# Quantised attention of an audio tower: the digit in bf16 lifted by 160, the ratio in 16 bits, a third scaling step on VectorE

## Chip, cores and metric

One Trainium2 chip, eight cores. Every core runs the whole program on its own share of the rows. The metric is the device time in microseconds of the slowest core.

## The reference, cut

The program is a tower of four attention and four feed-forward layers on 2 x 1024 tokens of width 192. The change lies in the last attention layer, an integer softmax with 12 heads. What it computes per row of scores:

```python
x_int = attn / scale; x_int = x_int - max(x_int)
x0_int = floor(-0.6931 / scale)
x_int = maximum(x_int, 30 * x0_int)
qq = floor(x_int / x0_int)                  # the "digit"
r = x_int - x0_int * qq
exp_int = maximum(floor((r * (r + b_int) + c_int) * 2.0 ** (30 - qq)), 0)
ratio = round(sum(exp_int) / maximum(exp_int, 1))
lf = floor(log2(ratio))
big = where(ratio - 2**lf >= 2**(lf - 1), lf + 1, lf)   # log2, rounded up from 1.5
weight = where(big >= 16, 0, 2.0 ** -big)
```

The weights then multiply the values.

## The kernel before, in words

Each engine has its own instruction queue, written out by hand in `attention3_heads`; the engines are ordered by semaphores alone. A core computes the scores of its 256 rows against 1024 keys for 12 heads, in 24 units (12 heads times 2 tiles of 128 rows), each unit a tile of 128 x 1024. Most tiles have two buffers, taken in turn by unit (`u % 2`).

A unit u goes through the engines like this:

- TensorE `scores(u)` (L1812) makes the scores in PSUM.
- VectorE `unit(u)` scales and rounds them to `n16` with the row maximum (L1889), makes small [P,1] values `near`, `lowest`, `peak` (L1892 to L1894), clips to `clipped_n` (L1898), makes `offset` and `bsq` (L1900, L1902), and writes `digit16` as 16-bit integer (L1907). In the trace `digit16` is called t_digit, as buffer numbers are left out.
- GpSimd `digits(u)` (L2001) copies `digit16` into `digit` in bf16; `powers(u)` (L2006) turns it into the bits of a power of two.
- TensorE `rest(u)` (L1822, L1823) forms clipped_n minus x0 times digit in PSUM with four matmuls; one PSUM buffer.
- ScalarE `squares(u)` (L1952) squares it with `bsq` as bias.
- VectorE `exponential(u)` (L1876) adds c, multiplies with the power, and sums. In VectorE's order it comes after `digit16` of unit u+1.
- ScalarE `ratios(u)` (L1958, L1959, L1962) takes logarithms and writes `ratio` as 32-bit integer. In ScalarE's loop it comes after `squares(u+1)`.
- GpSimd `wholes(u)` (L1995) turns the ratio into float, `exponents(u)` (L2015) takes the upper halves and makes the rounded exponent `big`. In GpSimd's loop the order is digits(u), powers(u), wholes(u-2), exponents(u-2).
- VectorE `weights_of(u)` (L1883) makes the weights; in VectorE's order it stands LAG = 4 units later, between `bsq` and `digit16`.
- TensorE `turn(u)` (L1830) transposes them, ScalarE `copy_turned(u)` (L1967) copies them out, TensorE `weigh(u)` (L1837) multiplies with the values.

The projections of queries, keys and values come before the loop and partly after unit 0. After the loop VectorE picks the core's own rows (L1941, L1943) and clips the output (L1946), while GpSimd goes on to split the next layer's weights into a high and a low part (L633, L635). `attention3_constants` makes the [P,1] constants during an earlier stage.

Of the kernel before, what the change touches and what calls it, by code (L numbers as in the profile page):

```python
# [14 lines left out]
ALU = mybir.AluOpType  # L15
# [30 lines left out]
SAME = (1.0, 0.0, ALU.mult, ALU.add)  # L46
# [1574 lines left out]
QMAX, QMIN = 127.0, -128.0  # L1621
ROUND = 12582912.0
V_SCALE = 2.0 ** 60
P_SCALE = 2.0 ** 111
EXP_C0, EXP_C1 = 0.35815147, 0.96963238


class Integer:


    def __init__(self, phase):
        sb = phase.sbuf
# [9 lines left out]
        self.low_near, self.inv_x0, self.minus_inv_x0 = (sb(n, [P, 1]) for n in ("low_near", "inv_x0", "minus_inv_x0"))  # L1642
        self.x0_ident = sb("x0_ident", [P, P], BF16)
        self.values = sb("values", [P, TILES, D], BF16)
        self.o = sb("o", [P, OWN_TILES, D], BF16)


def attention3_constants(phase, q, k, a):

    part = phase.part("s3_")  # L1650
    sb, sem = part.sbuf, part.semaphore
# [18 lines left out]
    def meanwhile(dve):  # L1670
# [66 lines left out]
def attention3_heads(phase, k, norm, q, spare):  # L1737
# [11 lines left out]
    square = sb("square", [P, 2, SEQ])  # L1749
    expo = sb("expo", [P, 2, SEQ])  # L1750
    log = sb("log", [P, SEQ])
    ratio = sb("ratio", [P, 2, SEQ], I32)
    whole = sb("whole", [P, 2, SEQ])
    digit16 = sb("digit16", [P, 2, SEQ], I16)
    big = sb("big", [P, 2, SEQ], I16)
    weights = sb("weights", [P, 2, SEQ], I16)
    weightsT = sb("weightsT", [P, 2, TPS, P], BF16)
# [13 lines left out]
    psQ, psV = banks(k, 4, 2), banks(k, 6, 2)  # L1771
    VALUE_PAIRS = TILES // 2

    LAG = 4
    names = ("own act_own scores_ready n_ready digit16_ready whole_ready digits_ready rest_ready square_ready power_ready exp_ready "
             "ratio_ready weights_ready turned copied weighed projected staged_ready clipped pool_turn big_ready queries_ready v_ready real_ready v_whole v_copied").split()
    s = {n: sem(n) for n in names}
    KEY_BLOCKS = SEQ // BLOCK
# [4 lines left out]
    def tensor(pe):  # L1783
# [31 lines left out]

        def rest(u):

            wait(pe, s["digits_ready"], u + 1)
            wait(pe, s["square_ready"], u)
            for blk in range(KEY_BLOCKS):  # L1820
                cols = slice(blk * BLOCK, (blk + 1) * BLOCK)
                pe.matmul(psR[:, blk, :], k.ident16[:, :], clipped_n[:, u % 2, cols], start=True, stop=False)  # L1822
                last = pe.matmul(psR[:, blk, :], q.x0_ident[:, :], digit[:, u % 2, cols], start=False, stop=True)  # L1823
            last.then_inc(s["rest_ready"], 1)
# [43 lines left out]
    def vector(dve):  # L1868
# [11 lines left out]
        def weights_of(u):  # L1880
            wait(dve, s["big_ready"], u + 1)
            wait(dve, s["turned"], u - 1)
            dve.tensor_scalar(weights[:, u % 2, :], big[:, u % 2, :], 0.0, -128.0, ALU.min, ALU.mult).then_inc(s["weights_ready"], 1)  # L1883

        def unit(u):
            c = slice(u, u + 1)
            wait(dve, s["scores_ready"], u + 1)

            dve.tensor_scalar(n16[:, :], psS[:, (u % 2) * 2:(u % 2) * 2 + 2, :].rearrange("p a b -> p (a b)"), q.fa[:, 0:1], QMIN,  # L1889
                              ALU.mult, ALU.max, accum_out=top[:, c]).then_inc(s["n_ready"], 1)  # L1890
            wait(dve, s["n_ready"], u + 1)
            own.step(dve.tensor_scalar(near[:, c], top[:, c], QMAX, ROUND, ALU.min, ALU.add))  # L1892
            dve.tensor_scalar(lowest[:, c], near[:, c], q.low_near[:, 0:1], QMIN, ALU.add, ALU.max)
            own.step(dve.tensor_scalar(peak[:, c], near[:, c], ROUND, None, ALU.subtract))  # L1894

            wait(dve, s["rest_ready"], u - 1)
            wait(dve, s["power_ready"], u - 1)
            dve.tensor_scalar(clipped_n[:, u % 2, :], n16[:, :], QMAX, lowest[:, c], ALU.min, ALU.max)  # L1898

            dve.tensor_scalar(offset[:, c], peak[:, c], q.minus_inv_x0[:, 0:1], -0.5 + 2.0 ** -10, ALU.mult, ALU.add)  # L1900
            wait(dve, s["square_ready"], u - 1)
            shifted = own.mark(dve.scalar_tensor_tensor(out=bsq[:, c], in0=peak[:, c], scalar=-1.0, in1=q.half_b[:, 0:1],  # L1902
                                                        op0=ALU.mult, op1=ALU.add))
# [44 lines left out]
    def scalar(act):  # L1948
# [6 lines left out]
        def ratios(u):  # L1955
            wait(act, s["exp_ready"], u + 1)
            wait(act, s["ratio_ready"], u)
            act.activation(logtotal[:, u:u + 1], total[:, u:u + 1], ACT.Ln)  # L1958
            act.activation(log[:, :], expo[:, u % 2, :], ACT.Ln).then_inc(s["act_own"], 1)  # L1959
            wait(act, s["act_own"], u + 1)  # L1960
            wait(act, s["whole_ready"], u - 1)
            act.activation(ratio[:, u % 2, :], log[:, :], ACT.Exp, bias=logtotal[:, u:u + 1], scale=-1.0).then_inc(s["ratio_ready"], 1)  # L1962

        def copy_turned(u):
# [23 lines left out]
        act.activation(staged[:, 0, 0:OWN_TILES * D], psO[:, 0:OWN_TILES * D], ACT.Copy, scale=q.fo[:, 0:1]).then_inc(s["staged_ready"], 1)  # L1988

    def gpsimd(pool):  # L1990
        def wholes(u):
            wait(pool, s["ratio_ready"], u + 1)
            wait(pool, s["big_ready"], u - 1)
            pool.sem_inc(s["pool_turn"], 1)
            pool.tensor_scalar(whole[:, u % 2, :], ratio[:, u % 2, :], *SAME).then_inc(s["whole_ready"], 1)  # L1995

        def digits(u):
            wait(pool, s["digit16_ready"], u + 1)
            wait(pool, s["rest_ready"], u - 1)
            pool.sem_inc(s["pool_turn"], 1)  # L2000
            pool.tensor_scalar(digit[:, u % 2, :], digit16[:, u % 2, :], *SAME).then_inc(s["digits_ready"], 1)  # L2001

        def powers(u):
            wait(pool, s["exp_ready"], u - 1)
            pool.sem_inc(s["pool_turn"], 1)
            pool.tensor_scalar(power[:, u % 2, :], digit16[:, u % 2, :], -2.0 ** 23, 157 * 2.0 ** 23, ALU.mult, ALU.add)\  # L2006
                .then_inc(s["power_ready"], 1)

        def exponents(u):
            wait(pool, s["whole_ready"], u + 1)  # L2010
            wait(pool, s["weights_ready"], u - 1)

            high = whole[:, u % 2, :].bitcast(I16).rearrange("p (n two) -> p n two", two=2)[:, :, 1]
# [249 lines left out]
```

## Time and profile before

| | |
|---|---|
| median of 3 runs | 1195.02 us (1194.99 to 1264.97) |
| span of the profiled execution, slowest core | 1193.0 us |
| spans of the eight cores | 1184.0 to 1193.0 us |
| busy, share of the span | TensorE 77%, VectorE 70%, ScalarE 41%, GpSimd 35% |
| stretch of the 24 units | from about 912 to 1084 us |
| granted TensorE clock, mean of the profiled core | 0.839 |

The profiled execution has no time of its own beside its span; 1195.02 - 1193.0 = 2.0 us is what the runs have around it. A busy share is a mean over many stages with different limits. In a row of the timeline the first number is the start in microseconds from the span's start, the second the time that the instruction took, waits for a port included; an idle time ahead of it stands in brackets with what ended it.

### The profile page before, as it was taken

How to read it: one execution, taken by the hardware profiler on the slowest of the kernel's cores; microseconds unless marked ns; L12 is line 12 of the kernel's file. 1: busy time of each engine (PE TensorE's matmuls, PEld its weight loads, DVE VectorE, ACT ScalarE, POOL GpSimd, SP SyncE). 2: the span in 40 equal slices, each digit the busy share in tenths (PEclk: the TensorE clock that was granted, in tenths of full speed). 3: DMA queues.
4: the chain of work that ended last, by engine and by line, in shares of the span. 5: the costliest groups of instructions: out<-in, count | busy, mean ns of one | idle time of the engine just before them, and what ended most of it. 6: DMA issues, size and time to landing. Idle time of an engine off the chain costs nothing. (4 is left out here: it accounts for less than half of the span.)

```text
span 1193.0 us, 13116 instructions; the slowest of 8 cores (1184.0 to 1193.0 us)
## 1 busy us (share of the span) xinstructions
PE 923.0 (77%) x4474; PEld 710.8 (60%) x4474; DVE 840.2 (70%) x1783; ACT 494.4 (41%) x727; POOL 417.5 (35%) x290
## 2 busy tenths in 40 slices
PE   4789898859889999696989698868956566653676
PEld 3556565538678878555778648747855133332676
DVE  5665666776767676515676583778985899966898
ACT  2265665734233323110423231443523577672443
POOL 1053444553223330022220030032302688873541
PEclk8788988978889999899999799978986655555879
DMA  2000000021111100310100300031002000002230
GB/s 72 15 1 9 9 1 9 3 99 54 54 41 39 45 1 1 94 58 3 35 1 1 109 1 1 1 82 31 23 1 93 1 1 1 1 1 61 86 140 27
DMA packets 18882, 38.85 MB, mean 33 GB/s; under 512 B 6304, under 2 KB 11552, under 8 KB 18816
## 3 DMA queue, kind: packets, MB, share of 16 engines
q1 hardware_dynamic: 18816, 38.01, 10.4%
q8 instruction: 36, 0.59, 0.2%
q14 instruction: 30, 0.25, 0.1%
HBM read 37.81 MB, written 0.20 MB: 32 GB/s over the span
## 5 line engine op out<-in xcount | busy, mean ns | idle before, releaser
L838 DVE TENSOR_TENSOR f_hid_low<-f_hid,f_hid_high 128x512 fp32r<-128x512 f32 (+1 forms) x158 | 139.8, 903 | 17.9 <-ACT f_hid_high L804 15.3
L776 PE MATMUL psum<-f_wb_split,f_hid_high 128*128 128x384 f32 x440 | 134.8, 371 | 10.1 <-DVE xn L871 7.9
L804 ACT ACTIVATE f_hid_high<-f_hid 128x512 fp32r<-128x512 f32 (+1 forms) x158 | 89.6, 567 | 94.0 <-DVE f_hid L827 90.3
L1297 POOL TENSOR_TENSOR a_expo_low<-a_expo,a_expo_high 128x1024 fp32r<-128x1024 f32 x36 | 86.5, 2405 | 105.6 <-ACT a_expo_high L1146 105.5
L827 DVE TENSOR_TENSOR f_hid<-f_silu,psum 128x512 f32<-128x512 f32 x78 | 53.5, 686 | 93.9 <-ACT f_silu L796 93.8
L778 PE MATMUL psum<-f_wb_split,f_hid_low 128*128 128x192 f32 x440 | 112.4, 256 | 0.0
L314 PE MATMUL psum<-x_high,f_wa_high 128*128 128x512 f32 x188 | 80.5, 428 | 24.3 <-DVE f_hid L827 22.1
L776 PEld LDWEIGHTS psum<-f_wb_split,f_hid_high 128*128 128x128 f32 x440 | 85.9, 195 | 15.9 <-issue 13.1
L796 ACT ACTIVATE f_silu<-psum 128x512 f32<-128x512 f32 x78 | 46.6, 597 | 112.9 <-PE psum L314 112.7
L778 PEld LDWEIGHTS psum<-f_wb_split,f_hid_low 128*128 128x128 f32 x440 | 86.9, 197 | 1.6
L323 POOL TENSOR_TENSOR n_rstd<-n_variance,minus_half 128x4 f32<-128x4 f32 x12 | 13.0, 1082 | 196.5 <-DVE n_variance L408 107.0
L314 PE MATMUL psum<-x_high,f_wa_low 128*128 128x512 f32 x188 | 78.2, 416 | 0.0
L314 PE MATMUL psum<-x_low,f_wa_high 128*128 128x512 f32 x188 | 78.0, 415 | 0.0
L871 DVE SCALAR_TENSOR_TENSOR h<-psum,f_weight,h 128x192 f32<-128x192 f32 x208 | 74.9, 411 | 4.1 <-PE psum L778 1.5
L314 PE MATMUL psum<-x_tail,f_wa_high 128*128 128x512 f32 x188 | 77.6, 413 | 0.0
L314 PE MATMUL psum<-x_tail,f_wa_low 128*128 128x512 f32 x188 | 77.2, 411 | 0.0
L799 ACT ACTIVATE f_hid<-psum,f_ba 128x256 f32<-128x256 f32 (+1 forms) x80 | 44.0, 550 | 75.0 <-PE psum L314 42.6
L519 PE MATMUL psum<-ident,xn 128*128 128x128 f32 x42 | 17.4, 418 | 70.0 <-ACT f_n_twice L560 31.3
L1822 PE MATMUL psum<-t_clipped_n,ident 128*128 128x512 bf16 x48 | 27.5, 572 | 55.8 <-POOL t_digit L2001 55.8
L1237 DVE TENSOR_REDUCE a_tops<-psum 128x1 f32<-128x512 f32 x96 | 61.7, 685 | 8.2 <-PE psum L1010 7.6
L648 POOL TENSOR_SCALAR f_wb_split<-f_w_wb 128x576 fp32r<-128x576 f32 (+1 forms) x21 | 13.1, 623 | 151.3 <-PE psum L778 150.1
L1146 ACT ACTIVATE a_expo_high<-a_expo 128x1024 fp32r<-128x1024 f32 x48 | 50.5, 1054 | 24.9 <-PE psum L1040 24.3
(375 smaller groups left out, 2501.6 us busy)
## 6 DMA issues: line engine op xcount, KB each, us to landing
f_w_wa<-in_f_in SPq DMA_DIRECT2D x21, 768.0 KB, 5.3
f_w_wb<-in_f_out SPq DMA_DIRECT2D x8, 576.0 KB, 5.8
f_w_wb<-in_f_out SPq DMA_DIRECT2D x13, 288.0 KB, 2.9
f_w_wa<-in_f_in SPq DMA_DIRECT2D x8, 256.0 KB, 3.1
po_pairs<-in_x SPq DMA_DIRECT2D x2, 768.0 KB, 7.1
f_w_wb<-in_f_out SPq DMA_DIRECT2D x8, 192.0 KB, 3.2
a_wqk<-in_a_wqk SPq DMA_DIRECT2D x6, 192.0 KB, 2.7
g_w_wa<-in_g_in SPq DMA_DIRECT2D x1, 768.0 KB, 6.2
```

What stands on the lines that cost most here:

```text
L314: last = pe.matmul(out, w[:, chunk, cols], x[:, columns], start=(n == 0), stop=(n == len(passes) - 1))
L776: pe.matmul(psD[:, s % OUT_SLOTS * tpb + t, 0:2 * D], hid_high[:, s % 2, f, cols], wb_split[:, e2, f].rearrange("p a b -> p (a b)"), start ...
L778: last = pe.matmul(psD[:, s % OUT_SLOTS * tpb + t, 0:D], hid_low[:, s % 2, f, cols], wb_split[:, e2, f, 0, :], start=False, stop=(f == chu ...
L796: act.activation(silu[:, n % 2, :], psA[:, 2 * (n % 2), 0:block], ACT.Silu).then_inc(silu_ready, 1)
L799: act.activation(hid[:, n % HID_SLOTS, :], psA[:, n % 4, 0:block], ACT.Gelu, bias=ba[:, e, f:f + 1]).then_inc(chunk_ready, 1)
L804: act.activation(hid_high[:, s % 2, f, :], hid[:, n % HID_SLOTS, :], ACT.Copy).then_inc(high_ready, 1)
L827: dve.tensor_tensor(hid[:, n % HID_SLOTS, :], silu[:, n % 2, :], psA[:, 2 * (n % 2) + 1, 0:block], ALU.mult).then_inc(chunk_ready, 1)
L838: dve.tensor_tensor(hid_low[:, s % 2, f, :], hid[:, slot, :], hid_high[:, s % 2, f, :].bitcast(F32), ALU.subtract).then_inc(hidden, 1)
L871: last = dve.scalar_tensor_tensor(out=target[:, tile, :], in0=part, scalar=weight[:, e2, tile:tile + 1], in1=target[:, tile, :], op0=ALU.m ...
L1146: act.activation(expo_high[:, kt % SLOTS, :], expo[:, kt % SLOTS, :], ACT.Copy).then_inc(s["high_ready"], 1)
L1237: dve.tensor_reduce(tops[:, blk, t:t + 1], psN[:, blk, :], AXX, ALU.max).then_inc(s["top_ready"], 1)
L1297: pool.tensor_tensor(expo_low[:, kt % SLOTS, :], expo[:, kt % SLOTS, :], expo_high[:, kt % SLOTS, :].bitcast(F32), ALU.subtract).then_inc( ...
```

## The change

- `digit16` and `digits` go. VectorE writes `digit` in bf16 at once, lifted by 160: `offset` carries the 160, and `bsq` takes it out again through a new constant `square_base` = 160 x0 + half_b. `bsq` becomes an operation with one tensor input.
- `powers` reads `digit`, with a constant that takes the 160 out.
- `ratio` is 16-bit unsigned integer. `wholes` on GpSimd goes; a new VectorE operation `thirds_of` scales the ratio by about 4/3 into bf16, so that the exponent field already rounds, and `exponents` reads its bits as 16-bit integers side by side.
- In `unit(u)` `weights_of(u - LAG)` moves between `near` and `lowest`, and `thirds_of(u - 2)` stands between `peak` and `clipped_n`. LAG goes from 4 to 3.
- GpSimd's loop is left with powers(u) and exponents(u-2).

```diff
+DIGIT_BASE = 160.0
+THIRDS = 4.0 / 3.0 * (1.0 - 2.0 ** -9) * (1.0 + 8e-6)
...
+        own.step(dve.tensor_scalar(q.square_base[:, :], q.x0[:, :], DIGIT_BASE, q.half_b[:, 0:1], ALU.mult, ALU.add))
...
-    ratio = sb("ratio", [P, 2, SEQ], I32)
-    whole = sb("whole", [P, 2, SEQ])
-    digit16 = sb("digit16", [P, 2, SEQ], I16)
+    ratio = sb("ratio", [P, 2, SEQ], U16)
+    thirds = sb("thirds", [P, 2, SEQ], BF16)
...
-    LAG = 4
+    LAG = 3
...
         def rest(u):
-            wait(pe, s["digits_ready"], u + 1)
+            wait(pe, s["digit_ready"], u + 1)
             wait(pe, s["square_ready"], u)
...
+        def thirds_of(u):
+            wait(dve, s["ratio_ready"], u + 1)
+            wait(dve, s["big_ready"], u - 1)
+            dve.tensor_scalar(thirds[:, u % 2, :], ratio[:, u % 2, :], THIRDS, 0.0, ALU.mult, ALU.add).then_inc(s["thirds_ready"], 1)
+
         def unit(u):
...
-            own.step(dve.tensor_scalar(near[:, c], top[:, c], QMAX, ROUND, ALU.min, ALU.add))
+            near_made = own.mark(dve.tensor_scalar(near[:, c], top[:, c], QMAX, ROUND, ALU.min, ALU.add))
+            if u >= LAG:
+                weights_of(u - LAG)
+            own.await_step(near_made)
             dve.tensor_scalar(lowest[:, c], near[:, c], q.low_near[:, 0:1], QMIN, ALU.add, ALU.max)
-            own.step(dve.tensor_scalar(peak[:, c], near[:, c], ROUND, None, ALU.subtract))
+            peak_made = own.mark(dve.tensor_scalar(peak[:, c], near[:, c], ROUND, None, ALU.subtract))
+            if u >= 2:
+                thirds_of(u - 2)
+            own.await_step(peak_made)
...
-            dve.tensor_scalar(offset[:, c], peak[:, c], q.minus_inv_x0[:, 0:1], -0.5 + 2.0 ** -10, ALU.mult, ALU.add)
+            dve.tensor_scalar(offset[:, c], peak[:, c], q.minus_inv_x0[:, 0:1], DIGIT_BASE - 0.5 + 2.0 ** -10, ALU.mult, ALU.add)
             wait(dve, s["square_ready"], u - 1)
-            shifted = own.mark(dve.scalar_tensor_tensor(out=bsq[:, c], in0=peak[:, c], scalar=-1.0, in1=q.half_b[:, 0:1],
-                                                        op0=ALU.mult, op1=ALU.add))
-            if u >= LAG:
-                weights_of(u - LAG)
+            shifted = own.mark(dve.tensor_scalar(bsq[:, c], peak[:, c], -1.0, q.square_base[:, 0:1], ALU.mult, ALU.add))
             own.await_step(shifted)
-            dve.tensor_scalar(digit16[:, u % 2, :], clipped_n[:, u % 2, :], q.inv_x0[:, 0:1], offset[:, c], ALU.mult, ALU.add)\
-               .then_inc(s["digit16_ready"], 1)
+            dve.tensor_scalar(digit[:, u % 2, :], clipped_n[:, u % 2, :], q.inv_x0[:, 0:1], offset[:, c], ALU.mult, ALU.add)\
+               .then_inc(s["digit_ready"], 1)
...
         for u in range(UNITS - LAG, UNITS):
+            if u >= UNITS - 2:
+                thirds_of(u)
             weights_of(u)
...
-            wait(act, s["whole_ready"], u - 1)
+            wait(act, s["thirds_ready"], u - 1)
             act.activation(ratio[:, u % 2, :], log[:, :], ACT.Exp, bias=logtotal[:, u:u + 1], scale=-1.0).then_inc(s["ratio_ready"], 1)
...
         def powers(u):
+            wait(pool, s["digit_ready"], u + 1)
             wait(pool, s["exp_ready"], u - 1)
...
         for u in range(UNITS):
-            digits(u)
             powers(u)
...
-            if u >= 2:
-                wholes(u - 2)
             if u >= 2:
                 exponents(u - 2)
```

## Rows read from the trace of the kernel before

**Rows 1.** The page, first part: busy us, share of the span, instructions.

```profile
PE 923.0 (77%) x4474; PEld 710.8 (60%) x4474; DVE 840.2 (70%) x1783; ACT 494.4 (41%) x727; POOL 417.5 (35%) x290
```

**Rows 2.** Busy times by stretch: columns in the first line; loop of the units.

```profile
core 2: us, PE busy (x) PEld busy (x) DVE busy (x) ACT busy (x) POOL busy (x), PEclk, DMA share, GB/s
...
942.00:1060.00 118.00, 71.55 (x414) 34.91 (x414) 115.74 (x241) 81.19 (x97) 100.65 (x81) 0.57 0.00 1
```

**Rows 3.** The chain that ended last, its first piece after 880 us.

```profile
1092.62 0.33 SPq L378
```

**Rows 4.** Timeline of VectorE over one unit: start, duration, engine, line, operation.

```profile
987.18 1.28 DVE L1907 TENSOR_SCALAR t_digit<-t_clipped_n,i_inv_x,t_offset 128x1024 int16<-128x1024 bf16 x1
988.38 1.26 DVE L1876 SCALAR_TENSOR_TENSOR t_expo<-t_square,i_c,t_power 128x1024 f32<-128x1024 f32 x1
...
989.58 1.27 DVE L1889 TENSOR_SCALAR_CACHE_REDUCE t_n<-psum,i_fa 128x1024 int16<-128x1024 f32 x1
...
991.39 0.56 DVE L1898 TENSOR_SCALAR t_clipped_n<-t_n,t_lowest 128x1024 bf16<-128x1024 int16 x1
...
991.99 0.86 DVE L1902 SCALAR_TENSOR_TENSOR t_bsq<-t_peak,i_half_b 128x1 f32<-128x1 f32 x1
992.78 0.41 DVE L1883 TENSOR_SCALAR t_weights<-t_big 128x1024 int16<-128x1024 int16 x1
993.11 1.28 DVE L1907 TENSOR_SCALAR t_digit<-t_clipped_n,i_inv_x,t_offset 128x1024 int16<-128x1024 bf16 x1
```

**Rows 5.** Timeline of GpSimd in the same unit.

```profile
988.67 1.88 POOL L2001 TENSOR_SCALAR t_digit<-t_digit 128x1024 bf16<-128x1024 int16 x1 [0.50 <-DVE t_digit L1907]
990.63 1.05 POOL L2006 TENSOR_SCALAR t_power<-t_digit 128x1024 int32<-128x1024 int16 x1
991.76 1.10 POOL L1995 TENSOR_SCALAR t_whole<-t_ratio 128x1024 f32<-128x1024 int32 x1
993.07 1.05 POOL L2015 TENSOR_SCALAR t_big<-t_whole 128x1024 int16<-128x1024 int16 x1 [0.21 <-POOL t_whole L1995]
```

**Rows 6.** Timelines of TensorE and ScalarE in the same unit.

```profile
990.61 0.61 PE L1822 MATMUL psum<-t_clipped_n,ident 128*128 128x512 bf16 x1 [2.67 <-POOL t_digit L2001]
...
992.53 1.11 ACT L1952 ACTIVATE t_square<-psum,t_bsq 128x1024 f32<-128x1024 f32 x1 [2.33 <-PE psum L1823]
...
994.72 1.15 ACT L1962 ACTIVATE t_ratio<-t_log,t_logtotal 128x1024 int32<-128x1024 f32 x1
995.77 1.00 ACT L1967 ACTIVATE t_weightsT<-psum 128x1024 bf16<-128x1024 bf16 x1
```

**Rows 7.** The same two steps in a unit with the higher clock.

```profile
1032.23 0.39 PE L1822 MATMUL psum<-t_clipped_n,ident 128*128 128x512 bf16 x1 [2.20 <-POOL t_digit L2001]
...
1033.30 1.11 ACT L1952 ACTIVATE t_square<-psum,t_bsq 128x1024 f32<-128x1024 f32 x1 [0.84 <-PE psum L1823]
```

**Rows 8.** Timeline before and in unit 1, while GpSimd is idle.

```profile
926.44 0.29 DVE L1916 TENSOR_SCALAR t_keys<-t_staged 128x512 bf16<-128x512 int16 x1 [0.53 <-ACT t_staged L1974]
...
926.79 0.60 PE L1812 MATMUL psum<-t_keys,t_queries 16*128 16x512 bf16 x2 [1.11 <-DVE t_keys L1916]
...
929.25 0.49 DVE L1898 TENSOR_SCALAR t_clipped_n<-t_n,t_lowest 128x1024 bf16<-128x1024 int16 x1
929.65 0.21 DVE L1900 TENSOR_SCALAR t_offset<-t_peak,i_minus_inv_x 128x1 f32<-128x1 f32 x1
929.78 0.15 DVE L1902 SCALAR_TENSOR_TENSOR t_bsq<-t_peak,i_half_b 128x1 f32<-128x1 f32 x1
929.96 0.55 DVE L1907 TENSOR_SCALAR t_digit<-t_clipped_n,i_inv_x,t_offset 128x1024 int16<-128x1024 bf16 x1
```

**Rows 9.** Timeline of the last unit, from its digit to the output clip.

```profile
1058.47 1.28 DVE L1907 TENSOR_SCALAR t_digit<-t_clipped_n,i_inv_x,t_offset 128x1024 int16<-128x1024 bf16 x1
...
1069.13 1.15 ACT L1962 ACTIVATE t_ratio<-t_log,t_logtotal 128x1024 int32<-128x1024 f32 x1
...
1071.76 1.05 POOL L2015 TENSOR_SCALAR t_big<-t_whole 128x1024 int16<-128x1024 int16 x1 [0.22 <-POOL t_whole L1995]
...
1084.13 0.26 DVE L1946 TENSOR_SCALAR i_o<-t_staged 128x384 bf16<-128x384 int16 x1
```

More of the change, by code:

```diff
@@ L21 @@
 I32 = mybir.dt.int32
+U16 = mybir.dt.uint16
 F32R = mybir.dt.float32r
@@ L1641, in __init__ @@
         self.fa, self.fo, self.x0, self.half_b, self.c = (sb(n, [P, 1]) for n in ("fa", "fo", "x0", "half_b", "c"))
-        self.low_near, self.inv_x0, self.minus_inv_x0 = (sb(n, [P, 1]) for n in ("low_near", "inv_x0", "minus_inv_x0"))
+        self.low_near, self.inv_x0, self.minus_inv_x0, self.square_base = (
+            sb(n, [P, 1]) for n in ("low_near", "inv_x0", "minus_inv_x0", "square_base"))
         self.x0_ident = sb("x0_ident", [P, P], BF16)
@@ L1772, in attention3_heads @@
     VALUE_PAIRS = TILES // 2
-    LAG = 4
-    names = ("own act_own scores_ready n_ready digit16_ready whole_ready digits_ready rest_ready square_ready power_ready exp_ready "
+    LAG = 3
+    names = ("own act_own scores_ready n_ready digit_ready thirds_ready rest_ready square_ready power_ready exp_ready "
              "ratio_ready weights_ready turned copied weighed projected staged_ready clipped pool_turn big_ready queries_ready v_ready real_ready v_whole v_copied").split()
@@ L1891, in unit @@
             wait(dve, s["n_ready"], u + 1)
-            own.step(dve.tensor_scalar(near[:, c], top[:, c], QMAX, ROUND, ALU.min, ALU.add))
+            near_made = own.mark(dve.tensor_scalar(near[:, c], top[:, c], QMAX, ROUND, ALU.min, ALU.add))
+            if u >= LAG:
+                weights_of(u - LAG)
+            own.await_step(near_made)
             dve.tensor_scalar(lowest[:, c], near[:, c], q.low_near[:, 0:1], QMIN, ALU.add, ALU.max)
-            own.step(dve.tensor_scalar(peak[:, c], near[:, c], ROUND, None, ALU.subtract))
+            peak_made = own.mark(dve.tensor_scalar(peak[:, c], near[:, c], ROUND, None, ALU.subtract))
+            if u >= 2:
+                thirds_of(u - 2)
+            own.await_step(peak_made)
             wait(dve, s["rest_ready"], u - 1)
             wait(dve, s["power_ready"], u - 1)
-            dve.tensor_scalar(clipped_n[:, u % 2, :], n16[:, :], QMAX, lowest[:, c], ALU.min, ALU.max)
-            dve.tensor_scalar(offset[:, c], peak[:, c], q.minus_inv_x0[:, 0:1], -0.5 + 2.0 ** -10, ALU.mult, ALU.add)
+            clipped_made = own.mark(dve.tensor_scalar(clipped_n[:, u % 2, :], n16[:, :], QMAX, lowest[:, c], ALU.min, ALU.max))
+            dve.tensor_scalar(offset[:, c], peak[:, c], q.minus_inv_x0[:, 0:1], DIGIT_BASE - 0.5 + 2.0 ** -10, ALU.mult, ALU.add)
             wait(dve, s["square_ready"], u - 1)
-            shifted = own.mark(dve.scalar_tensor_tensor(out=bsq[:, c], in0=peak[:, c], scalar=-1.0, in1=q.half_b[:, 0:1],
-                                                        op0=ALU.mult, op1=ALU.add))
-            if u >= LAG:
-                weights_of(u - LAG)
+            shifted = own.mark(dve.tensor_scalar(bsq[:, c], peak[:, c], -1.0, q.square_base[:, 0:1], ALU.mult, ALU.add))
             own.await_step(shifted)
-            dve.tensor_scalar(digit16[:, u % 2, :], clipped_n[:, u % 2, :], q.inv_x0[:, 0:1], offset[:, c], ALU.mult, ALU.add)\
-               .then_inc(s["digit16_ready"], 1)
+            dve.tensor_scalar(digit[:, u % 2, :], clipped_n[:, u % 2, :], q.inv_x0[:, 0:1], offset[:, c], ALU.mult, ALU.add)\
+               .then_inc(s["digit_ready"], 1)
             if u >= 1:
@@ L1990, in gpsimd @@
     def gpsimd(pool):
[L1991 to L2001, printed above, removed]
         def powers(u):
+            wait(pool, s["digit_ready"], u + 1)
             wait(pool, s["exp_ready"], u - 1)
             pool.sem_inc(s["pool_turn"], 1)
-            pool.tensor_scalar(power[:, u % 2, :], digit16[:, u % 2, :], -2.0 ** 23, 157 * 2.0 ** 23, ALU.mult, ALU.add)\
+            pool.tensor_scalar(power[:, u % 2, :], digit[:, u % 2, :], -2.0 ** 23, (157.0 + DIGIT_BASE) * 2.0 ** 23, ALU.mult, ALU.add)\
                 .then_inc(s["power_ready"], 1)
         def exponents(u):
-            wait(pool, s["whole_ready"], u + 1)
+            wait(pool, s["thirds_ready"], u + 1)
             wait(pool, s["weights_ready"], u - 1)
-            high = whole[:, u % 2, :].bitcast(I16).rearrange("p (n two) -> p n two", two=2)[:, :, 1]
             pool.sem_inc(s["pool_turn"], 1)
-            pool.tensor_scalar(big[:, u % 2, :], high, 1.0 / 128, 2.0 ** -9 - 127 - 16, ALU.mult, ALU.add).then_inc(s["big_ready"], 1)
+            pool.tensor_scalar(big[:, u % 2, :], thirds[:, u % 2, :].bitcast(I16), 1.0 / 128, 2.0 ** -8 - 0.5 - 127 - 16, ALU.mult, ALU.add)\
+                .then_inc(s["big_ready"], 1)
         def values(n):
@@ L2029, in gpsimd @@
             if u >= 2:
-                wholes(u - 2)
-            if u >= 2:
                 exponents(u - 2)
         for u in (UNITS - 2, UNITS - 1):
-            wholes(u)
             exponents(u)
```

## The prediction

> **What bounds the kernel now.** I read the page's busy times first, because they name no bound by themselves: no engine is busy for more than 77% of the span [rows 1]. The change lies in one stage, so I asked next for the busy times by stretch. In the 118 us where the attention units run one after another VectorE is busy for 115.74 us, GpSimd for 100.65, ScalarE for 81 and TensorE for 72 [rows 2]. VectorE therefore sets the pace there, and the granted clock is 0.57, mostly the lower of its two levels, 1.2 GHz. The chain that ended last is followed back only to the first DMA issue after this stage, at 1092.62 us [rows 3]. The phase boundary stands ahead of it, so I let a shift of the stage's end pass on whole.
>
> The timeline of VectorE shows why it is full. One unit goes from the start of t_digit at 987.18 to the next at 993.11, 5.93 us without a gap [rows 4]. But not all of that is work. In the first units, where GpSimd was idle, t_bsq takes 0.15 us and t_digit 0.55 [rows 8]. In the full loop they take 0.86 and 1.28 [rows 4]. GpSimd's rows say what they lie against: t_digit starts at 993.11, just behind GpSimd's t_big of 993.07, and ends about 0.27 us after it; t_bsq ends with t_whole, at 992.86; GpSimd's own t_digit, begun behind VectorE's t_expo, stretches from 1.05 us (the length of its other operations) to 1.88 [rows 4, 5]. So 0.71 + 0.73 us of VectorE's unit is blocking by GpSimd.
>
> The mean over the loop is what I sum against: t_digit of unit 1 starts at 929.96 [rows 8], that of unit 23 at 1058.47 [rows 9], so 22 periods last 128.51 us, 5.84 each.
>
> **The change, part by part.**
>
> GpSimd. Copying the digit (1.88 us) and turning the ratio into float (1.10) go [rows 5]. What stays is t_power and t_big, 1.05 each. t_power now reads bf16: the 1024-wide operations of GpSimd that aren't blocked all take 1.05 to 1.10, whatever their types, so I take 1.05, with the blocked 1.88 as the upper end and no gain below. Either is hidden: GpSimd has over 3 us free in each unit.
>
> VectorE. t_bsq becomes an operation with one tensor input, 0.15 us as in [rows 8], and no longer waits. t_digit is written as bf16 and is unblocked: 0.55. A new wide operation comes, t_thirds, 16-bit integer to bf16. Its nearest row is t_weights, also 16 bits in and out with constants: 0.41 long, 0.33 to the next start [rows 4]. That is the lower end too; the upper end is a 1024-wide operation that runs at the slow rate, t_n with 1.27 [rows 4]. I take 0.33, as t_clipped_n, which also makes bf16 from 16-bit integers, takes 0.40 to 0.49 unblocked [rows 8]. The extra small operation in the constants is one [P,1] step of about 0.2 us [rows 8], nothing if the other engines' work covers it; I add 0.2.
>
> ScalarE. t_ratio is written as 16 bits instead of 32. It takes 1.15; the shortest 1024-wide row that writes 16 bits is t_weightsT with 1.00 [rows 6]. I keep 1.15 and hold 1.00 for the low side; no ScalarE row of this width is longer.
>
> The order. Here lies the point of this forecast. Before, t_ratio of unit u-2 was read by GpSimd after the digit of unit u, so nobody on VectorE waited for it. Now VectorE itself reads it: thirds_of(u-2) stands in unit u ahead of t_clipped_n and t_digit of unit u. ScalarE makes t_ratio(u-2) only after t_square(u-1), because its loop runs squares(u-1), then ratios(u-2). And t_square(u-1) needs TensorE's rest(u-1), which needs t_digit(u-1). So from one digit to the next there is now a closed round through three engines. Queued behind the waiting t_thirds are t_clipped_n, t_offset, t_bsq, t_digit and then t_expo; TensorE's rest and through it ScalarE wait for them.
>
> The round, from the start of one t_digit to the next:
> - t_digit 0.55 [rows 8];
> - VectorE to TensorE 0.06: t_keys ends at 926.73, the matmul on it starts at 926.79 [rows 8];
> - the four matmuls of rest, from the first to the start of t_square: 990.61 to 992.53, 1.92 at the lower clock level [rows 6];
> - t_square, the small logarithm, t_log and t_ratio: 992.53 to 995.87 (994.72 + 1.15), 3.34 [rows 6];
> - ScalarE to VectorE, taken as the same 0.06;
> - t_thirds 0.33, t_clipped_n 0.40, t_offset 0.13, t_bsq 0.18, each start to start [rows 4, 8].
>
> Sum: 6.97 us. VectorE's own queue is shorter. After the digit, t_expo and t_n take 1.20 + 1.27 and the small t_near about 0.18 of the 0.54 us that three small operations fill up to t_clipped_n [rows 4]. Then comes t_weights, which now waits for a t_big that GpSimd makes in the same period. GpSimd's operation behind t_expo ends 2.17 us after t_expo's start (990.55 against 988.38), the next 1.05 + 0.08 later, at 3.30 [rows 4, 5]. So VectorE is through with t_weights at 0.55 + 3.36 + 0.33 = 4.24 and, after two more small operations, stands at t_thirds at 4.60, while t_ratio is there at 5.93. It waits 1.3 us in each unit, and the port blocks that went were cover that no longer matters.
>
> Loop: 22 x 6.97 = 153.3, less 128.5, is +24.8 us.
>
> Tail. After the last digit the chain shortens. From the digit's start to the first matmul it was 3.43 us (987.18 to 990.61) and becomes 0.61: -2.82 [rows 4, 6]. From the end of the last t_ratio (1069.13 + 1.15 = 1070.28) to the end of the last t_big (1072.81) it was 2.53 [rows 9]; now 0.06 + 0.41 for t_thirds, 0.21 from VectorE to GpSimd (988.46 to 988.67 [rows 4, 5]) and 1.05 make 1.73: -0.80. What follows the last t_big, up to the output clip at 1084.13 [rows 9], hangs on GpSimd's next work and isn't touched. With LAG 3 one transpose copy less is left for the end; it isn't on that path.
>
> Sum: +24.8 - 3.6 + 0.2 = +21.4 us. The profiled execution has a span of 1193.0, the runs a median of 1195.0, so 2.0 us lie around the span. The span becomes 1214.4 and the time 1216.4 us, 1.8% slower.
>
> **The clock in that sum.** Of the 22 units after the first, 17 have 1.92 or 1.93 us in the matmul term, five 1.07 to 1.79; the shortest goes from 1032.23 to 1033.30 [rows 7]. Their mean is 1.80. TensorE will have the same work in a longer period, so I take the lower level throughout; with the mean the period is 6.85 and the time 1213.8. With 1.00 for t_ratio it is 3.3 us lower again. Own range of this case: 1210 to 1221.
>
> **The rivals.**
>
> A. VectorE stays the bound and the blocks removed pay off: not slower. This decides if t_ratio is there when VectorE reaches t_thirds, that is if the round is no longer than VectorE's queue. That queue is 1.20 + 1.81 + 0.33 + 0.33 + 0.40 + 0.13 + 0.18 + 0.55 = 4.93, plus 0.71 of waiting for t_big, 5.64 us. 22 x 5.64 - 128.5 - 3.6 + 0.2 = -7.8, so 1187 us. For it speak the blocks of [rows 4, 5]; against it that the round would have to lose 1.3 us, more than its whole clock-dependent part can give. The Trainium skill's page "SBUF — State Buffer", section "Who interferes with whom", states that VectorE and GpSimd share a pair of ports which one of them holds for a whole instruction while the other is blocked; the rows agree (0.71 and 0.73 us a unit). By that rule alone, with two operations fewer on GpSimd, the time would be this case's.
>
> B. The round binds, but TensorE gets its high level, 2.4 GHz, throughout: 1.07 instead of 1.92, a period of 6.12. 22 x 6.12 - 128.5 = +6.1, the tail -3.6 - 0.9, +0.2: 1196.9 us, no change. Some units before do run so [rows 7]; but the stage's mean of 0.57 speaks against it [rows 2].
>
> C. t_thirds doesn't run fast on unsigned 16-bit integers: 1.27 instead of 0.41, which adds 0.86 to every round. 22 x 7.83 - 128.5 = +43.8, the tail -2.8, +0.2: 1236 us, 3.4% slower. No row reads unsigned integers; those with signed ones are fast [rows 4, 8].
>
> **How the numbers follow.** The round at the lower clock gets 0.72, A 0.08, B 0.08, C 0.12. The forecast is the first case, 1216.4 us. The range takes it with B, 1196 to 1222, and leaves A and C out, 0.20. Two per cent, about what a measurement of this kernel tells from no change, is 1218.9: C and the upper part of the first case (0.13) lie above it, slower 0.25. Below 1171 lies hardly anything, 0.02. The rest, 0.73, is within 2%.
>
> **What would show it.** Right: starts of t_digit 6.8 to 7.0 us apart; VectorE idle ahead of t_thirds for about 1.3 us a unit, some 29 us in all, released by ScalarE's t_ratio; t_bsq near 0.15, t_digit near 0.55; GpSimd with two long rows a unit, some 1.9 and 1.05 us, instead of four; the last t_big 10.7 us after the last digit's start instead of 14.3. Wrong: no idle time ahead of t_thirds with a period below 5.9 (A); a matmul term near 1.1 (B); t_thirds at 1.2 us or more (C); or a wait for t_big at t_weights longer than the one at t_thirds.

## The result, and the profile after

The changed kernel takes 1222.82 us in the median of 5 runs (1219.15 to 1284.67), the kernel before 1195.46 beside it (1194.99 to 1264.97). The ratio is 1.0172, with a 95% interval of 1.0099 to 1.0245: slower, though by more or less than 2% it leaves open. The medians lie 27.4 us apart, the interval is worth 12 to 29 us. The upper ends of both ranges are executions in which the cores of one die ran at a lower clock; the ratios here and below leave those out, as do the figures given for one run.

The page of the changed kernel, its span and its first part (busy us, share, instructions):

```profile
span 1220.5 us, 13067 instructions; the slowest of 8 cores (1206.5 to 1220.5 us)
...
PE 933.6 (76%) x4474; PEld 723.5 (59%) x4474; DVE 820.0 (67%) x1808; ACT 494.4 (41%) x727; POOL 370.7 (30%) x242
```

Beside [rows 1], VectorE and GpSimd together are busy for 67 us less (an operation blocked at the ports counts as busy), and the span is 27.5 us longer. So the loss isn't work of these two engines. The stretch of the units says where it lies (windows view, columns as in [rows 2]):

```profile
942.00:1060.00 118.00, 63.98 (x350) 30.10 (x350) 80.82 (x220) 69.36 (x83) 49.75 (x34) 0.54 0.00 1
```

VectorE was busy for 115.74 of these 118 us and is now busy for 80.82; no engine is full any more. The view of waits names what VectorE waits for in that stretch (engine, line, releaser: us in total, times, longest us):

```profile
DVE t_thirds L1892 <- ACT t_ratio L1976: 23.7, 16, 1.5
DVE t_weights L1887 <- POOL t_big L2016: 11.2, 17, 0.7
```

The same view of the kernel before holds one wait of VectorE:

```profile
DVE t_clipped_n L1898 <- DVE t_peak L1894: 0.2, 1, 0.2
```

Over all 24 units the waits at t_thirds add up to 35.0 us (the view of the tile t_thirds: idle time of its engine ahead of it, times):

```profile
  ACT t_ratio L1976: 35.0, 24
```

One unit of VectorE, to be read beside [rows 4]:

```profile
991.58 0.55 DVE L1919 TENSOR_SCALAR t_digit<-t_clipped_n,i_inv_x,t_offset 128x1024 bf16<-128x1024 bf16 x1
992.04 1.28 DVE L1880 SCALAR_TENSOR_TENSOR t_expo<-t_square,i_c,t_power 128x1024 f32<-128x1024 f32 x1
993.24 1.28 DVE L1898 TENSOR_SCALAR_CACHE_REDUCE t_n<-psum,i_fa 128x1024 int16<-128x1024 f32 x1
...
995.38 0.43 DVE L1887 TENSOR_SCALAR t_weights<-t_big 128x1024 int16<-128x1024 int16 x1 [0.66 <-POOL t_big L2016]
...
997.47 0.43 DVE L1892 TENSOR_SCALAR t_thirds<-t_ratio 128x1024 bf16<-128x1024 uint16 x1 [1.48 <-ACT t_ratio L1976]
997.81 0.48 DVE L1913 TENSOR_SCALAR t_clipped_n<-t_n,t_lowest 128x1024 bf16<-128x1024 int16 x1
998.20 0.21 DVE L1915 TENSOR_SCALAR t_offset<-t_peak,i_minus_inv_x 128x1 f32<-128x1 f32 x1
998.33 0.20 DVE L1917 TENSOR_SCALAR t_bsq<-t_peak,i_square_base 128x1 f32<-128x1 f32 x1
998.57 0.55 DVE L1919 TENSOR_SCALAR t_digit<-t_clipped_n,i_inv_x,t_offset 128x1024 bf16<-128x1024 bf16 x1
```

From digit to digit it is 6.99 us. The blocks of [rows 4] are gone (t_digit 0.55 for 1.28, t_bsq 0.20 for 0.86), and two waits stand in their place. TensorE and ScalarE in the same unit close the round, as in [rows 6]:

```profile
992.18 0.61 PE L1826 MATMUL psum<-t_clipped_n,ident 128*128 128x512 bf16 x1 [3.09 <-DVE t_digit L1919]
...
994.10 1.12 ACT L1966 ACTIVATE t_square<-psum,t_bsq 128x1024 f32<-128x1024 f32 x1 [2.75 <-PE psum L1827]
...
996.29 1.15 ACT L1976 ACTIVATE t_ratio<-t_log,t_logtotal 128x1024 uint16<-128x1024 f32 x1
```

Each step begins when the one before ends: digit to 992.13, matmul at 992.18, square at 994.10, ratio to 997.44, thirds at 997.47. TensorE idles 3.09 us ahead of the matmul and ScalarE 2.75 ahead of the square. VectorE, TensorE and ScalarE wait for each other in turn.

### The profile page after: what moved, and what is told of

Read it like the earlier page. It is cut to its first block and busy times, and to the rows that moved or that the text cites. A ratio compares the mean times of both kernels' runs of the same rounds, so it can differ in the third digit from the quotient of the medians.

```text
span 1220.5 us, 13067 instructions; the slowest of 8 cores (1206.5 to 1220.5 us)
## 1 busy us (share of the span) xinstructions
PE 933.6 (76%) x4474; PEld 723.5 (59%) x4474; DVE 820.0 (67%) x1808; ACT 494.4 (41%) x727; POOL 370.7 (30%) x242
## 5 line engine op out<-in xcount | busy, mean ns | idle before, releaser
L839 DVE TENSOR_TENSOR f_hid_low<-f_hid,f_hid_high 128x512 fp32r<-128x512 f32 (+1 forms) x158 | 135.6, 875 | 23.0 <-ACT f_hid_high L805 20.7
L777 PE MATMUL psum<-f_wb_split,f_hid_high 128*128 128x384 f32 x440 | 138.2, 380 | 6.8 <-DVE xn L872 4.5
L777 PEld LDWEIGHTS psum<-f_wb_split,f_hid_high 128*128 128x128 f32 x440 | 89.4, 203 | 10.5 <-issue 8.6
L779 PEld LDWEIGHTS psum<-f_wb_split,f_hid_low 128*128 128x128 f32 x440 | 90.6, 206 | 1.7
L2009 POOL TENSOR_SCALAR t_power<-t_digit 128x1024 int32<-128x1024 bf16 x24 | 44.3, 1848 | 115.2 <-DVE t_digit L1919 115.2
L1826 PEld LDWEIGHTS psum<-t_clipped_n,ident 128*128 128x128 bf16 x48 | 6.1, 126 | 99.4 <-DVE t_digit L1919 92.6
```

Source lines behind the costliest of these rows:

```text
L777: pe.matmul(psD[:, s % OUT_SLOTS * tpb + t, 0:2 * D], hid_high[:, s % 2, f, cols], wb_split[:, e2, f].rearrange("p a b -> p (a b)"), start ...
L779: last = pe.matmul(psD[:, s % OUT_SLOTS * tpb + t, 0:D], hid_low[:, s % 2, f, cols], wb_split[:, e2, f, 0, :], start=False, stop=(f == chu ...
L839: dve.tensor_tensor(hid_low[:, s % 2, f, :], hid[:, slot, :], hid_high[:, s % 2, f, :].bitcast(F32), ALU.subtract).then_inc(hidden, 1)
L2009: pool.tensor_scalar(power[:, u % 2, :], digit[:, u % 2, :], -2.0 ** 23, (157.0 + DIGIT_BASE) * 2.0 ** 23, ALU.mult, ALU.add)\
```

## The experiments

The theory: the round digit, rest, square, ratio, thirds, digit sets the period, because VectorE reads the ratio of unit u-2 ahead of the digit of unit u, while ScalarE makes that ratio only after the square of unit u-1. The rivals: VectorE's queue sets it (with its waits for GpSimd), the longer queue of ScalarE as such does, or the lifted digit is what costs.

**after_again**: the changed kernel unaltered, for its time and its stage once more.

> The changed kernel once more, unaltered, beside the kernel before on one chip. The theory of the round (digit, rest, square, ratio, thirds, next digit) expects 21 to 22 us over before, a ratio near 1.018, with all of it between the first digit and the output clip (191.2 us instead of 169.4) and nothing in the stages ahead. The rival, that the change also slows something outside this stage, expects a ratio of 1.022 or more and a first digit some 3.5 us later in the mean over the cores, as the first profile had it.

Measured: 1218.48 us (1216.99 to 1220.40) against 1195.47, a ratio of 1.020 (1.0173 to 1.0227), +23.0 us. The interval holds the ratios that both theories expected, so the profile has to decide. From the first digit to the output clip the stage takes 191.2 to 191.4 us on the eight cores, as in the first profile (191.2 to 191.5); before it took 169.3 to 169.5 on seven cores and 170.3 on the eighth. Core 0 of the kernel before and then of this run (tile views; behind the durations the first and last start):

```profile
L1907 DVE TENSOR_SCALAR t_digit<-t_clipped_n,i_inv_x,t_offset x24: 545/1278/1281, 915.5 to 1059.3; 128x1024 int16<-128x1024 bf16 x24
L1946 DVE TENSOR_SCALAR i_o<-t_staged x1: 259/259/259, 1084.9 to 1084.9; 128x384 bf16<-128x384 int16 x1
```

```profile
L1919 DVE TENSOR_SCALAR t_digit<-t_clipped_n,i_inv_x,t_offset x24: 545/545/546, 910.3 to 1079.6; 128x1024 bf16<-128x1024 bf16 x24
L1960 DVE TENSOR_SCALAR i_o<-t_staged x1: 260/260/260, 1101.6 to 1101.6; 128x384 bf16<-128x384 int16 x1
```

So some 21.8 us lie in this stage, in both profiles (21 on the one core). Most of what the first measurement has beyond that (27.4 in all) doesn't come back: its first digits started on average 3.5 us later than before (915.3 for 911.8), in the second profile no later. Over the ten profiles of this case these means lie between 908.6 and 915.3, though the kernels differ ahead of this stage by one small constant at most; so I take the 3.5 us for scatter of the stages ahead, which differ from one execution to the next; the 2 us left over were not traced.

**ratio_first**: ScalarE makes the ratio of the unit before ahead of the square, so that the ratio no longer hangs on the newest digit. No other line changes.

```diff
         for u in range(UNITS):
-            squares(u)
             if u >= 1:
                 ratios(u - 1)
+            squares(u)
```

> In ScalarE's loop ratios(u-1) is put ahead of squares(u); nothing else is altered. The round then loses rest and square: thirds_of(u-2) needs only expo(u-2), a logarithm and an exponential after it. Round theory: the wait ahead of t_thirds goes from 1.5 us a unit to 0.1 or less, the period from 6.99 to about 5.5 us (VectorE's own queue with its wait for t_big), the time falls by some 33 us to about 1187, under the kernel before. Rival, VectorE's queue or the shared ports set the 7 us: the period stays near 7.

Measured: 1182.51 us, 0.9891 (0.9860 to 0.9921) of before. VectorE of this kernel:

```profile
987.91 0.55 DVE L1919 TENSOR_SCALAR t_digit<-t_clipped_n,i_inv_x,t_offset 128x1024 bf16<-128x1024 bf16 x1
...
991.71 0.43 DVE L1887 TENSOR_SCALAR t_weights<-t_big 128x1024 int16<-128x1024 int16 x1 [0.66 <-POOL t_big L2016]
992.24 0.42 DVE L1892 TENSOR_SCALAR t_thirds<-t_ratio 128x1024 bf16<-128x1024 uint16 x1
...
993.33 0.55 DVE L1919 TENSOR_SCALAR t_digit<-t_clipped_n,i_inv_x,t_offset 128x1024 bf16<-128x1024 bf16 x1
```

The period is 5.42 us and the wait at t_thirds is gone. The same instructions on every engine, two steps exchanged in one queue, are worth 36 us against after_again (33 were expected). The wait for t_big stays, 0.66 us a unit; it was there all along and now counts.

**weights_twice**: VectorE makes the weights a second time into a tile that nobody reads, so its queue ahead of t_thirds is longer.

```diff
             wait(dve, s["turned"], u - 1)
+            dve.tensor_scalar(unused[:, :], big[:, u % 2, :], 0.0, -128.0, ALU.min, ALU.mult)
             dve.tensor_scalar(weights[:, u % 2, :], big[:, u % 2, :], 0.0, -128.0, ALU.min, ALU.mult).then_inc(s["weights_ready"], 1)
```

> VectorE makes the weights of every unit twice (the first time into a tile that nobody reads), 0.35 us more work a unit in front of t_thirds. Round theory: it fits into the 1.5 us that VectorE waits there, the period stays 6.99 and the wait falls to about 1.1. Rival, VectorE is the bound: 21 units times 0.35 are 7 us more, the period 7.34.

Measured, in one run: 1222.08 us, and from the first digit to the last 169.3 to 169.5 us on the eight cores, where the changed kernel has 169.1 to 169.4. The period stays at 6.99 us. VectorE of this kernel:

```profile
986.95 0.43 DVE L1888 TENSOR_SCALAR t_unused<-t_big 128x1024 int16<-128x1024 int16 x1 [0.66 <-POOL t_big L2018]
...
989.04 0.43 DVE L1894 TENSOR_SCALAR t_thirds<-t_ratio 128x1024 bf16<-128x1024 uint16 x1 [1.15 <-ACT t_ratio L1978]
```

The added operation is taken out of the wait at t_thirds, 1.15 us for 1.48, and costs nothing in the loop. A kernel bound by VectorE would have become 0.33 us a unit slower.

**log_twice**: ScalarE takes the wide logarithm twice, the first time into a tile that nobody reads. Its queue has room: it idles 2.75 us in a unit.

```diff
             act.activation(logtotal[:, u:u + 1], total[:, u:u + 1], ACT.Ln)
+            act.activation(unused[:, :], expo[:, u % 2, :], ACT.Ln)
             act.activation(log[:, :], expo[:, u % 2, :], ACT.Ln).then_inc(s["act_own"], 1)
```

> ScalarE takes the logarithm of every unit twice (the first time into a tile that nobody reads), 1.07 us more a unit, though it is idle for 2.75 us in each. Round theory: the logarithm lies on the round, so the period grows by 1.07 to about 8.06 and the time by 24 us to about 1243. Rival, the round isn't what binds: no change, the extra work goes into ScalarE's idle time.

Measured, in one run: 1239.18 us. VectorE of this kernel first, then ScalarE:

```profile
988.22 0.55 DVE L1920 TENSOR_SCALAR t_digit<-t_clipped_n,i_inv_x,t_offset 128x1024 bf16<-128x1024 bf16 x1
...
995.05 0.43 DVE L1893 TENSOR_SCALAR t_thirds<-t_ratio 128x1024 bf16<-128x1024 uint16 x1 [2.42 <-ACT t_ratio L1978]
...
996.15 0.55 DVE L1920 TENSOR_SCALAR t_digit<-t_clipped_n,i_inv_x,t_offset 128x1024 bf16<-128x1024 bf16 x1
```

```profile
991.85 1.05 ACT L1974 ACTIVATE t_unused<-t_expo 128x1024 f32<-128x1024 f32 x1
992.79 1.04 ACT L1975 ACTIVATE t_log<-t_expo 128x1024 f32<-128x1024 f32 x1
993.87 1.15 ACT L1978 ACTIVATE t_ratio<-t_log,t_logtotal 128x1024 uint16<-128x1024 f32 x1
...
998.68 1.11 ACT L1967 ACTIVATE t_square<-psum,t_bsq 128x1024 f32<-128x1024 f32 x1 [2.75 <-PE psum L1828]
```

ScalarE still idles 2.75 us ahead of the square, and yet the period grows to 7.93 by just the 0.94 us from the first logarithm to the second; VectorE's wait grows by as much, from 1.48 to 2.42. An engine with room sets the period when its instructions lie on a round. The time is 4 us under the expected 1243. From the first digit to the output clip the stage takes 213.9 us, 22.6 more than in the changed kernel, where I had expected 24, having taken 1.07 for the step; the rest of the 4 us, in a single run, was not traced.

**thirds_later**: the other way out. VectorE and GpSimd take the ratio one unit later; LAG goes back to 4 and the tail takes the three last units.

```diff
-    LAG = 3
+    LAG = 4
...
-            if u >= 2:
-                thirds_of(u - 2)
+            if u >= 3:
+                thirds_of(u - 3)
...
-            if u >= 2:
-                exponents(u - 2)
-        for u in (UNITS - 2, UNITS - 1):
+            if u >= 3:
+                exponents(u - 3)
+        for u in (UNITS - 3, UNITS - 2, UNITS - 1):
             exponents(u)
```

> thirds_of and exponents are taken one unit later (u-3 instead of u-2) and LAG is 4; ScalarE's order is that of the changed kernel. Round theory: the round now has two periods for its 7 us, the wait ahead of t_thirds goes, and VectorE's queue with its wait for t_big sets 5.4 us, as where ScalarE's order was turned; time about 1182. Rival, it was ScalarE's order itself (square ahead of ratio) that cost the time: the period stays above 6.

Measured: 1179.69 us, 0.9868 (0.9816 to 0.9920) of before, a period of 5.42 us. Two edits on different engines, each of which opens the round, come to the same period: what is left over is VectorE's queue with its wait for t_big (VectorE of this kernel):

```profile
986.14 0.55 DVE L1919 TENSOR_SCALAR t_digit<-t_clipped_n,i_inv_x,t_offset 128x1024 bf16<-128x1024 bf16 x1
...
989.94 0.43 DVE L1887 TENSOR_SCALAR t_weights<-t_big 128x1024 int16<-128x1024 int16 x1 [0.66 <-POOL t_big L2016]
...
990.46 0.41 DVE L1892 TENSOR_SCALAR t_thirds<-t_ratio 128x1024 bf16<-128x1024 uint16 x1
...
991.55 0.55 DVE L1919 TENSOR_SCALAR t_digit<-t_clipped_n,i_inv_x,t_offset 128x1024 bf16<-128x1024 bf16 x1
```

**later_and_ordered**: thirds_later, and VectorE's small operations stand together right behind t_n, so that t_weights comes later, and t_thirds between t_clipped_n and t_digit.

```diff
-            near_made = own.mark(dve.tensor_scalar(near[:, c], top[:, c], QMAX, ROUND, ALU.min, ALU.add))
+            own.step(dve.tensor_scalar(near[:, c], top[:, c], QMAX, ROUND, ALU.min, ALU.add))
+            dve.tensor_scalar(lowest[:, c], near[:, c], q.low_near[:, 0:1], QMIN, ALU.add, ALU.max)
+            own.step(dve.tensor_scalar(peak[:, c], near[:, c], ROUND, None, ALU.subtract))
+            dve.tensor_scalar(offset[:, c], peak[:, c], q.minus_inv_x0[:, 0:1], DIGIT_BASE - 0.5 + 2.0 ** -10, ALU.mult, ALU.add)
+            wait(dve, s["square_ready"], u - 1)
+            dve.tensor_scalar(bsq[:, c], peak[:, c], -1.0, q.square_base[:, 0:1], ALU.mult, ALU.add)
             if u >= LAG:
                 weights_of(u - LAG)
-            own.await_step(near_made)
...
             clipped_made = own.mark(dve.tensor_scalar(clipped_n[:, u % 2, :], n16[:, :], QMAX, lowest[:, c], ALU.min, ALU.max))
...
+            if u >= 3:
+                thirds_of(u - 3)
+            own.await_step(clipped_made)
```

> As thirds_later, and in VectorE's unit all small operations (near, lowest, peak, offset, bsq) come right behind t_n, then weights, clipped, thirds, digit. While VectorE does t_n from PSUM and the small ones it needs no port that GpSimd holds, so t_power and t_big should lie wholly against them. Expected: no wait for t_big (0.66 us a unit before), period near 4.95, time about 1172, a ratio near 0.98. Rival, the wait for t_big turns into a block of t_weights at the port: the period stays near 5.4, time 1182.

Measured: 1169.90 us in the median of 5 runs, 0.9789 (0.9758 to 0.9820) of before. It beats both kernels. VectorE first, then GpSimd:

```profile
984.79 0.54 DVE L1915 TENSOR_SCALAR t_digit<-t_clipped_n,i_inv_x,t_offset 128x1024 bf16<-128x1024 bf16 x1
...
988.40 0.20 DVE L1906 TENSOR_SCALAR t_bsq<-t_peak,i_square_base 128x1 f32<-128x1 f32 x1
988.59 0.43 DVE L1887 TENSOR_SCALAR t_weights<-t_big 128x1024 int16<-128x1024 int16 x1
...
989.66 0.54 DVE L1915 TENSOR_SCALAR t_digit<-t_clipped_n,i_inv_x,t_offset 128x1024 bf16<-128x1024 bf16 x1
```

```profile
985.54 1.88 POOL L2005 TENSOR_SCALAR t_power<-t_digit 128x1024 int32<-128x1024 bf16 x1 [1.86 <-DVE t_digit L1915]
987.51 1.04 POOL L2012 TENSOR_SCALAR t_big<-t_thirds 128x1024 int16<-128x1024 int16 x1
```

The period is 4.87 us with no wait in the round and no block on VectorE: t_big ends at 988.55 and t_weights, which reads it, starts at 988.59. The small operations fill the time in which t_weights had waited. VectorE sets the pace again, with its own work alone.

**digit_alone**: the kernel before, with the first half of the change only: the digit in bf16, lifted, bsq with one tensor input, GpSimd without its copy. Ratio, weights, order and LAG stay as before.

```diff
-            dve.tensor_scalar(digit16[:, u % 2, :], clipped_n[:, u % 2, :], q.inv_x0[:, 0:1], offset[:, c], ALU.mult, ALU.add)\
-               .then_inc(s["digit16_ready"], 1)
+            dve.tensor_scalar(digit[:, u % 2, :], clipped_n[:, u % 2, :], q.inv_x0[:, 0:1], offset[:, c], ALU.mult, ALU.add)\
+               .then_inc(s["digit_ready"], 1)
...
         for u in range(UNITS):
-            digits(u)
             powers(u)
```

> The kernel before with only the first half of the change: the digit in bf16 straight from VectorE, bsq with one tensor input; ratio as 32 bits, wholes and exponents on GpSimd, LAG 4, order as before. No wait of VectorE for ScalarE exists here. Round theory: this half is a gain. GpSimd has three operations left, of which two still block VectorE's fast operations; period 5.3 to 5.4, time about 1182. Rival, the half with the digit is what made the change slower: over 1195.

Measured: 1177.96 us, 0.9856 (0.9823 to 0.9888) of before; a period of 5.21. VectorE, then GpSimd:

```profile
988.34 1.10 DVE L1885 TENSOR_SCALAR t_weights<-t_big 128x1024 int16<-128x1024 int16 x1
989.36 0.53 DVE L1908 TENSOR_SCALAR t_digit<-t_clipped_n,i_inv_x,t_offset 128x1024 bf16<-128x1024 bf16 x1
```

```profile
988.11 1.04 POOL L2011 TENSOR_SCALAR t_big<-t_whole 128x1024 int16<-128x1024 int16 x1 [0.21 <-POOL t_whole L1996]
```

I had expected 5.3 to 5.4 and two blocks left. One of the two blocks of a unit is gone (t_bsq takes 0.20 us in every unit); the other has moved from t_digit to t_weights, which ends 0.29 us behind t_big (988.34 + 1.10 against 988.11 + 1.04). The Trainium skill's page "SBUF — State Buffer", section "Who interferes with whom", states that, between GpSimd and a VectorE operation in a fast mode that uses the shared ports too, these ports go for a whole instruction to the engine that issues first and that the other blocks fully; this pair of rows agrees. So the digit's half of the change is a gain of 1.4% by itself, and the loss belongs to the ratio's half.

**ratio_alone**: the changed kernel, with the digit again as 16-bit integer that GpSimd copies into bf16.

```diff
-            dve.tensor_scalar(digit[:, u % 2, :], clipped_n[:, u % 2, :], q.inv_x0[:, 0:1], offset[:, c], ALU.mult, ALU.add)\
-               .then_inc(s["digit_ready"], 1)
+            dve.tensor_scalar(digit16[:, u % 2, :], clipped_n[:, u % 2, :], q.inv_x0[:, 0:1], offset[:, c], ALU.mult, ALU.add)\
+               .then_inc(s["digit16_ready"], 1)
...
         for u in range(UNITS):
+            digits(u)
             powers(u)
```

> The other half alone: thirds on VectorE with the order and LAG of the changed kernel, but the digit still written as 16-bit integer and copied by GpSimd. The round then holds the way over GpSimd too: 3.43 us from the digit's start to the first matmul instead of 0.6. Round theory: period 6.99 + 2.8 = 9.8 us, time about 1280. Rival, VectorE's queue sets the pace: under 7 us a unit, about 1220 or less.

Measured, in one run: 1266.71 us, 71.5 more than the 1195.21 of before beside it; a period of 9.09. VectorE, GpSimd and TensorE of one unit:

```profile
987.75 0.55 DVE L1920 TENSOR_SCALAR t_digit<-t_clipped_n,i_inv_x,t_offset 128x1024 int16<-128x1024 bf16 x1
...
996.84 0.55 DVE L1920 TENSOR_SCALAR t_digit<-t_clipped_n,i_inv_x,t_offset 128x1024 int16<-128x1024 bf16 x1
```

```profile
988.51 1.88 POOL L2010 TENSOR_SCALAR t_digit<-t_digit 128x1024 bf16<-128x1024 int16 x1 [4.97 <-DVE t_digit L1920]
```

```profile
990.44 0.61 PE L1827 MATMUL psum<-t_clipped_n,ident 128*128 128x512 bf16 x1 [5.26 <-POOL t_digit L2010]
```

The copy now lies on the round: 2.69 us from digit to matmul (987.75 to 990.44) instead of 0.60, which is the whole difference between 9.09 and 6.99. I had expected 3.43, the 2.83 more that stand in [rows 4, 6]; but there the digit itself was blocked behind t_big, and here GpSimd is long idle when it starts.

So each half was tried alone, and they don't add: the digit's half gains 17 us by itself, and on top of the ratio's half it gains 48 (1266.71 against 1218.48), as it takes GpSimd's copy out of the round that the ratio's half had closed.

## Why the prediction came out as it did

The forecast was 1216.4 us, with a range of 1196 to 1222; measured were 1222.8, 0.8 above the range, and, in the second measurement, 1218.5. The mechanism held; three things were off (the time of t_bsq, the length of the wait at t_thirds, and the stages ahead, which had no term). Its steps:

- **The round binds.** It holds: ratio_first and thirds_later open it and win 36 and 39 us against after_again, weights_twice lengthens VectorE for nothing, log_twice lengthens the round and is paid for in full.
- **Its length.** Forecast 6.97, measured 6.99. Digit to matmul 0.60 (0.61 forecast), rest 1.92, square to the end of the ratio 3.34, hand-off 0.03 for 0.06, t_thirds 0.34 for 0.33, t_clipped_n 0.39 for 0.40, t_offset 0.13. The term that was off is t_bsq to t_digit, 0.24 for 0.18: t_bsq takes 0.20 us and not 0.15. The 0.15 was the row of its old form with two tensor inputs; the row of its new form stood beside it, t_offset with 0.21 [rows 8]. The other terms, too long by 0.04 us together, hid most of that, so the sum came closer than this term by luck.
- **The loop and the tail.** The 22 periods take 153.8 us (935.63 to 1089.45), 25.3 more than before; 24.8 were forecast. From the start of the last digit to the end of the last t_big it is 10.70 us (rows below), as forecast, and 11.32 from there to the output clip's start, the same as in [rows 9].
- **The wait at t_thirds.** Forecast 1.3 us a unit and 29 in all, measured 1.48 and 35.0 in 24 units. VectorE stands there 4.41 us behind the digit's start, not 4.60: the digit takes 0.46 to the next start instead of its full 0.55, and the small operations are shorter. t_big came when forecast: 995.34, 3.30 us behind t_expo's start.
- **The clock.** I took the lower level throughout. The stretch's mean of the granted clock fell from 0.57 [rows 2] to 0.54, and the rest term is 1.92 or 1.93 us in 22 of the 23 units after the first and 1.89 in the other. Rival B had asked for a term near 1.1.
- **t_thirds** takes 0.43 us from unsigned integers: rival C falls.
- **The port blocks.** They went, as rival A said, and the time rose all the same, as the round was closed. With the round open the period falls to 5.42 us (rival A had priced VectorE's queue at 5.64) and to 4.87, against 5.84; the order of the operations has a share in that. In digit_alone, which closes no round, it is 5.21 with one block fewer.
- **The rest of the time.** Loop, tail and the start of the units make the stage 21.8 us longer, against +21.2 forecast. The 27.4 of the first measurement exceed that, and of the excess the second profile takes the 3.5 us of late first digits off the change. I had allowed nothing for scatter of the stages ahead, and the upper end of 1222 came from no term; how near a measurement comes to 1216.4 depends in part on that scatter, which is luck. The 0.2 us added for the constant fits its row (0.215 us in the trace); whether it delays the units no run tells apart.

The tail in the changed kernel, VectorE, ScalarE and GpSimd, beside [rows 9]:

```profile
1089.45 0.55 DVE L1919 TENSOR_SCALAR t_digit<-t_clipped_n,i_inv_x,t_offset 128x1024 bf16<-128x1024 bf16 x1
...
1111.47 0.26 DVE L1960 TENSOR_SCALAR i_o<-t_staged 128x384 bf16<-128x384 int16 x1
```

```profile
1097.29 1.15 ACT L1976 ACTIVATE t_ratio<-t_log,t_logtotal 128x1024 uint16<-128x1024 f32 x1
```

```profile
1099.11 1.04 POOL L2016 TENSOR_SCALAR t_big<-t_thirds 128x1024 int16<-128x1024 int16 x1 [2.09 <-DVE t_thirds L1892]
```

## What to carry to other kernels

When an operation moves to another engine, write down for each of its inputs which instruction of this or the last unit it hangs on, and follow that back to the engine that now waits: if the way comes back to an instruction queued behind the wait, it is a round. Its length in start-to-start times, divided by the number of units that it goes back, is the least period, however idle the engines are: 6.99 us where it goes back one unit, while thirds_later, which lets it go back two, came down to the 5.42 of VectorE's queue. Here an exchange of two steps or one unit more of lag opened it, worth 36 to 39 us of 1218. Only then do savings of work and of port blocks reach the time, and the order of small operations can fill the waits that are left.

## What the runs showed of the hardware

- Two wide ScalarE operations of which the second needs nothing of the first start 0.94 us apart, though each shows 1.05 long (log_twice, 991.85 and 992.79). To the ratio, which reads the logarithm, it is 1.08 us (992.79 to 993.87). So the operation set between two others cost 0.11 us less here than its row shows.
- GpSimd's block isn't bound to one victim. Of two neighbouring VectorE operations it was t_digit before and t_weights in digit_alone, whichever came first behind t_big's start, and it cost 0.67 to 0.73 us each time. Not hindered were t_n, which reads PSUM (1.28 us in unit 1 of the kernel before, where GpSimd is idle, 1.27 in [rows 4] and 1.28 in the changed kernel beside its operations), and the operations on one value per partition with one tensor input: t_bsq, 0.86 us with two tensor inputs [rows 4], takes 0.20 in digit_alone while t_big runs (988.22).
- GpSimd's t_power takes 1.88 us behind VectorE's t_expo, as the copy of the digit did in [rows 5]: the stretch went to the operation that now stands there. The forecast's part on GpSimd took 1.05, with 1.88 as the upper end; its reckoning of when t_big comes, and its signs, had the longer one. It is hidden either way.
